# Projection: the second norm's scale taken from the first's variance, and the turned copies split around the gates

**Trace summary.** How to read it: one execution, slowest core, us unless ns; L and a number is a source line. 1 busy time by engine, 2 the same in 40 slices (tenths; PEclk the granted TensorE clock), 3 DMA queues, 4 the chain that set the end, 5 groups by cost and what they waited for, 6 DMA issues and landing times. The chain is left out here.

```text
span 2394.8 us, 36822 instructions
## 1 busy us (share of the span) xinstructions
PE 2054.6 (86%) x11830; PEld 1107.1 (46%) x11831; DVE 1151.2 (48%) x2166; ACT 1502.5 (63%) x1917; POOL 824.0 (34%) x654
## 2 busy tenths in 40 slices
PE   4766732689999999999999995999985999999993
PEld 2444421223232322222222222667563888888882
DVE  5887755776534324123211111366654555555556
ACT  2455432489999999999999993222321444444444
POOL 2342322443312111101100001243323777777774
PEclk9888865699999999999999997999996999999996
DMA  3243445766664445424332213112102333333234
GB/s 85 70 103 85 111 115 153 170 182 152 162 149 110 101 110 126 113 70 103 83 79 65 71 40 102 44 48 67 36 27 65 92 92 92 92 92 92 92 92 153
DMA packets 132063, 232.65 MB, mean 97 GB/s; under 512 B 27378, under 2 KB 51186, under 8 KB 131955
## 3 DMA queue, kind: packets, MB, share of 16 engines
q1 hardware_dynamic: 108626, 174.01, 27.6%
q0 software_dynamic: 19104, 48.81, 8.0%
q10 hardware_dynamic: 4224, 8.39, 0.9%
HBM read 164.01 MB, written 67.11 MB: 97 GB/s over the span
## 5 line engine op out<-in xcount | busy, mean ns | idle before, releaser
L813 ACT ACTIVATE ex<-ps_s 128x1024 f32<-128x1024 f32 (+3 forms) x1152 | 984.7, 1128 | 85.5 <-DVE ps_s L917 79.1
L831 PE MATMUL ps_s<-qs,ks 48*128 48x512 f32 (+3 forms) x2304 | 503.9, 481 | 108.0 <-DMA ks<-rows_scratch 55.0
L846 PE MATMUL ps_o<-ex,vx 128*32 128x512 f32 (+3 forms) x4608 | 587.1, 582 | 0.4 <-ACT ex L813 0.4
L831 PEld LDWEIGHTS ps_s<-qs,ks 48*128 48x128 f32 x2304 | 216.0, 188 | 676.4 <-ACT ex L813 487.7
L917 DVE TENSOR_TENSOR ps_s<-ps_s,causal 128x256 f32<-128x256 f32 x256 | 101.8, 429 | 644.2 <-PE ps_s L831 644.2
L1713 DVE SCALAR_TENSOR_TENSOR y<-ps_yy,comb,y 128x256 f32 x480 | 199.2, 478 | 153.0 <-issue 149.3
L1645 POOL TENSOR_TENSOR wl<-raw,wh 128x768 fp32r<-128x768 f32 x122 | 226.1, 1853 | 25.0 <-ACT wh L1620 25.0
L1651 POOL TENSOR_TENSOR hlo<-hh,hhi 128x512 fp32r<-128x512 f32 x120 | 156.5, 1304 | 142.7 <-ACT hhi L1631 142.7
L1627 ACT ACTIVATE sg<-ps_g 128x512 f32<-128x512 f32 x120 | 71.9, 599 | 184.8 <-PE ps_u L1665 184.8
L846 PEld LDWEIGHTS ps_o<-ex,vx 128*32 128x32 f32 x4608 | 91.7, 109 | 136.5 <-issue 120.7
L1665 PE MATMUL ps_yy<-wh,hhi 128*128 128x256 f32 x480 | 136.4, 284 | 4.9 <-issue 4.5
(11 more groups left out here) (201 smaller groups left out, 2995.1 us busy)
## 6 DMA issues: line engine op xcount, KB each, us to landing
ks<-rows_scratch SPq DMA_DIRECT2D x288, 192.0 KB, 3.8
raw<-in_experts_w SPq DMA_DIRECT2D x122, 384.0 KB, 3.0
unit_in<-unit_scratch POOLq DMA_DIRECT2D x14, 1280.0 KB, 13.3
rows_scratch<-high POOLq DMA_DIRECT2D x56, 256.0 KB, 6.0
qs<-rows_scratch SPq DMA_DIRECT2D x64, 192.0 KB, 4.0
unit_scratch<-qkt ACTq DMA_DIRECT2D x8, 1024.0 KB, 4.2
att_scratch<-att_out SPq DMA_DIRECT2D x32, 256.0 KB, 3.9
rows_scratch<-low POOLq DMA_DIRECT2D x28, 256.0 KB, 6.5
```

The lines of the kernel that those rows point to most:

```text
L813: s.activation(ex[step % ERING][:, 2 * p:2 * p + 2, off:], ps_s[u % SRING][:, :, off:], ACT.Exp, scale=DH ** -0.5 / QSCALE).then_inc(s_ex, 1)
L831: ins = t_.matmul(ps_s[u % SRING][:, i, off:], ks[s % KRING][lo:lo + SROWS, p, j * P:(j + 1) * P], qs[n % 2][lo:lo + SROWS, p, off:], star ...
L846: ins = t_.matmul(ps_o[n % 2][h * VW:(h + 1) * VW, off:], vx[:, kb, head, :], ex[step % ERING][:, h, off:], start=opens(step), stop=closes ...
```

**Old kernel.**

| | before |
|---|---|
| median of 3 runs | 2394.78 us (2394.2 to 2396.65) |
| the profiled execution | 2396.89 us, its span 2394.8 us |
| PE (TensorE matmul) busy | 2054.6 us, 86% |
| DVE (VectorE) busy | 1151.2 us, 48% |
| ACT (ScalarE) busy | 1502.5 us, 63% |
| POOL (GpSimd) busy | 824.0 us, 34% |
| first instruction of the second stage (a load) | 345.26 us |
| last stage's first load | 2364.03 us |

**Task.**

```python
def _layernorm(x, eps=1e-05):                # no gain, no bias
    return (x - mean(x)) / sqrt(var(x) + eps)

x0 = _layernorm(x)                           # outer norm; x0 is also the residual
xn = _layernorm(x0) * ln1_g + ln1_b          # the attention block's own norm
q, k = l2norm(xn @ Wq, per head), l2norm(xn @ Wk, per head)
v = xn @ Wv
clock = softplus(xn @ clock_w + clock_b)     # 16 heads
q, k = rope(q), rope(k)
gj = -softplus(xn @ gate_w + gate_b)
gcp = exp(clip(cumsum(gj, axis=rows), -60, 50))
p = xn @ p_w + p_b                           # with its running maximum
...                                          # attention, MLP, experts
out = x2 + _layernorm(y)                     # the last stage
```

**Modification.**

- The second norm has no statistics of its own. Its mean is taken as zero, and its variance as that of the first norm times the square of the first's scale. GpSimd works that out in four small operations more, and then scales all four tiles of x0 in one product.
- The turning back of a chunk's q and k is split: tiles 0 and 1 come right after the q and k matmuls of the next chunk, tiles 2 and 3 after its clock matmuls, and the clock's turn after its value matmuls. On ScalarE the copies follow: tiles 0 and 1 after the squares, 2 and 3 after Ln, the clock after the value copies.
- Gate matmuls go ahead of those of the clock, and the square root ahead of the clock's copies.
- Two tiles of values share a bank and a copy; the clock's bias goes in first, once a bank.
- In the last stage two loads at most are under way at a time, with two semaphores instead of eight.

```diff
--- before.py
+++ after.py
@@ -68,8 +68,9 @@
 
 
     LN_STEPS = 2
-    DVE_STEPS = 2 * LN_STEPS + 7 + KT
-    USES = 2 + 2 * KT + TPC
+    DVE_STEPS = LN_STEPS + 7 + KT
+    VTILES = 2
+    USES = 2 + 2 * KT + TPC // VTILES
     GW = KT * CH + TPC * H
     BACK = TPC + 1
     with ExitStack() as ctx:
@@ -101,6 +102,8 @@
         mv = sb("mv", [P, TPC, 2])
         veps = sb("veps", [P, TPC])
         rstd = sb("rstd", [P, TPC])
+        var2 = sb("var2", [P, TPC])
+        rstd2 = sb("rstd2", [P, TPC])
         xnt = sb("xnt", [P, KT, CH])
         ssq = sb("ssq", [P, TPC, 2 * H])
         nrm = sb("nrm", [P, TPC, 2 * H])
@@ -131,6 +134,9 @@
         s_var = sem("p1_var")
         s_veps = sem("p1_veps")
         s_rstd = sem("p1_rstd")
+        s_var2 = sem("p1_var2")
+        s_veps2 = sem("p1_veps2")
+        s_rstd2 = sem("p1_rstd2")
         s_x0 = sem("p1_x0")
         s_x0out = sem("p1_x0out")
         s_xn = sem("p1_xn")
@@ -229,10 +235,14 @@
             v.memset(epst[:, :], EPS).then_inc(s_dve, 1)
             v.memset(carry[:, :], 0.0).then_inc(s_dve, 1)
 
-            def layernorm(st, c, src, out, nth, out_sem):
-
+            def first_norm(st, c):
+                dve.wait_ge(s_x, 16 * (c + 1))
+
+                dve.wait_ge(s_x0out, 16 * c)
+                dve.wait_ge(s_rstd2, c)
+                dve.wait_ge(s_xn, c)
                 for t in range(TPC):
-                    ins = v.bn_stats(stats[:, t, :], src[:, t, :])
+                    ins = v.bn_stats(stats[:, t, :], xin[:, t, :])
                 st.step(ins)
                 st.done()
 
@@ -240,24 +250,11 @@
                 for t in range(TPC):
                     ins = v.bn_aggr(mv[:, t, :], stats[:, t, :])
                 ins.then_inc(s_var, 1)
-                dve.wait_ge(s_rstd, 2 * c + nth)
+                dve.wait_ge(s_rstd, c + 1)
                 for t in range(TPC):
-                    ins = v.tensor_scalar(out[:, t, :], src[:, t, :], mv[:, t, 0:1], rstd[:, t:t + 1],
+                    ins = v.tensor_scalar(x0[:, t, :], xin[:, t, :], mv[:, t, 0:1], rstd[:, t:t + 1],
                                           ALU.subtract, ALU.mult)
-                ins.then_inc(out_sem, 1)
-
-            def first_norm(st, c):
-                dve.wait_ge(s_x, 16 * (c + 1))
-
-                dve.wait_ge(s_x0out, 16 * c)
-                dve.wait_ge(s_xn, c)
-                layernorm(st, c, xin, x0, 1, s_x0)
-
-            def second_norm(st, c):
-                dve.wait_ge(s_x0, c + 1)
-
-                dve.wait_ge(s_xt, c)
-                layernorm(st, c, x0, xn, 2, s_xn)
+                ins.then_inc(s_x0, 1)
 
             def by_head(x):
                 return x.rearrange("p t (h d) -> p (t h) d", d=DH)
@@ -266,7 +263,7 @@
                 return x[:, :, :].rearrange("p t (h a) -> p (t h) a", a=1).to_broadcast([P, TPC * 2 * H, DH])
 
             def body(c, before, after):
-                st = Steps(dve, s_dve, c * DVE_STEPS + 4 + 2 * LN_STEPS)
+                st = Steps(dve, s_dve, c * DVE_STEPS + 4 + LN_STEPS)
 
                 def step(ins):
                     st.step(ins)
@@ -280,8 +277,6 @@
                 dve.wait_ge(s_wr, USES * c + KT)
                 v.tensor_reduce(keep["pmax"][:, :, bass.ds(c, 1)].rearrange("p m a -> p (m a)"), px[:, :, :], AX.X,
                                 ALU.max).then_inc(s_pmax, 1)
-                if after:
-                    second_norm(st, c + 1)
                 dve.wait_ge(s_nrm, c + 1)
                 step(v.tensor_scalar(nrm[:, :, :], nrm[:, :, :], 1e-12, None, ALU.max))
                 step(v.reciprocal(rnrm[:, :, :], nrm[:, :, :]))
@@ -324,7 +319,6 @@
 
             st = Steps(dve, s_dve, 4)
             first_norm(st, 0)
-            second_norm(st, 0)
             dve.wait_ge(s_const, 16 * NLOADS)
             chunks(dve, body)
 
@@ -333,16 +327,35 @@
             g = nc.gpsimd
             pool.wait_ge(s_dve, 4)
 
-            def root(nth):
-                pool.wait_ge(s_var, nth + 1)
+            def roots(c):
+
+
+                pool.wait_ge(s_var, c + 1)
                 g.tensor_tensor(veps[:, :], mv[:, :, 1], epst[:, :], ALU.add).then_inc(s_veps, 1)
-                pool.wait_ge(s_veps, nth + 1)
+                pool.wait_ge(s_veps, c + 1)
+                pool.wait_ge(s_x0, c)
                 g.tensor_tensor(rstd[:, :], veps[:, :], neghalf[:, :], ALU.pow).then_inc(s_rstd, 1)
+                pool.wait_ge(s_rstd, c + 1)
+                g.tensor_tensor(var2[:, :], mv[:, :, 1], rstd[:, :], ALU.mult).then_inc(s_var2, 1)
+                pool.wait_ge(s_var2, 2 * c + 1)
+                g.tensor_tensor(var2[:, :], var2[:, :], rstd[:, :], ALU.mult).then_inc(s_var2, 1)
+                pool.wait_ge(s_var2, 2 * c + 2)
+                g.tensor_tensor(veps[:, :], var2[:, :], epst[:, :], ALU.add).then_inc(s_veps2, 1)
+                pool.wait_ge(s_veps2, c + 1)
+                g.tensor_tensor(rstd2[:, :], veps[:, :], neghalf[:, :], ALU.pow).then_inc(s_rstd2, 1)
+
+            def second_norm(c):
+                pool.wait_ge(s_x0, c + 1)
+                pool.wait_ge(s_rstd2, c + 1)
+                pool.wait_ge(s_xt, c)
+                g.tensor_tensor(xn[:, :, :], x0[:, :, :],
+                                rstd2[:, :].rearrange("p (t a) -> p t a", a=1).to_broadcast([P, TPC, D]),
+                                ALU.mult).then_inc(s_xn, 1)
 
             def body(c, before, after):
                 if after:
-                    root(2 * (c + 1))
-                    root(2 * (c + 1) + 1)
+                    roots(c + 1)
+                    second_norm(c + 1)
 
                 pool.wait_ge(s_qkn, c + 1)
 
@@ -356,8 +369,8 @@
                                               rot[:, :, :, i].to_broadcast([P, 2 * H, DH // 2]), ALU.mult)
                 ins.then_inc(s_rs, 1)
 
-            root(0)
-            root(1)
+            roots(0)
+            second_norm(0)
             for half in range(2):
                 g.memset(keep["vx"][:, half * NT // 2:(half + 1) * NT // 2, :, DH:], 1.0).then_inc(s_ones, 1)
             pool.wait_ge(s_const, 16 * NLOADS)
@@ -366,7 +379,6 @@
         @block.scalar
         def _(act):
             s = nc.scalar
-            act.wait_ge(s_const, 16 * NLOADS)
 
             def turned_in(c):
 
@@ -378,18 +390,20 @@
                                        scale=g1[:, m:m + 1])
                 ins.then_inc(s_xnt, 1)
 
-            def turned_back(c):
-
-                act.wait_ge(s_qktout, 16 * c)
-                for t in range(TPC):
+            def turned_back(c, part):
+                if part == 0:
+                    act.wait_ge(s_qktout, 16 * c)
+                for t in range(2 * part, 2 * part + 2):
                     act.wait_ge(s_rt, BACK * c + t + 1)
                     s.activation(qkt[:, :, t * P:(t + 1) * P], ps_xt[:, t % 2, :].rearrange("p (m n) -> p m n", n=P),
                                  ACT.Copy).then_inc(s_qkt, 1)
+
+            def turned_clock(c):
+                act.wait_ge(s_qkt, BACK * c + TPC)
+                act.dma_start(qkt_dram[bass.ds(c, 1)].rearrange("a p m n -> p (a m) n"), qkt[:, :, :]).then_inc(s_qktout, 16)
                 act.wait_ge(s_clkout, 16 * c)
                 act.wait_ge(s_rt, BACK * (c + 1))
                 s.activation(clkt[:, :], ps_xt[0:H, 0, :], ACT.Copy).then_inc(s_qkt, 1)
-                act.wait_ge(s_qkt, BACK * c + TPC)
-                act.dma_start(qkt_dram[bass.ds(c, 1)].rearrange("a p m n -> p (a m) n"), qkt[:, :, :]).then_inc(s_qktout, 16)
 
             def gates(c):
                 act.wait_ge(s_gclip, c + 1)
@@ -409,23 +423,25 @@
                     act.wait_ge(s_qk, TPC * c + t + 1)
                     s.activation(sq[:, t, :], ps_qk[:, t, :], ACT.Square).then_inc(s_sq, 1)
 
+                if before:
+                    turned_back(c - 1, 0)
                 act.wait_ge(s_softclk, c)
+                for m in range(KT):
+                    use = KT + m
+                    act.wait_ge(s_w, USES * c + use + 1)
+                    s.activation(gx[:, m * CH:(m + 1) * CH], ps_w[:, use % 2, :], ACT.Identity,
+                                 bias=gpb[:, m:m + 1]).then_inc(s_wr, 1)
+
+                act.wait_ge(s_qkn, c)
+                act.wait_ge(s_ssq, c + 1)
+                s.activation(nrm[:, :, :], ssq[:, :, :], ACT.Sqrt).then_inc(s_nrm, 1)
                 for i in range(2):
-                    use = KT + i
+                    use = 2 * KT + i
                     act.wait_ge(s_w, USES * c + use + 1)
                     lo = KT * CH + i * 2 * H
                     s.activation(gx[:, lo:lo + 2 * H], ps_w[:, use % 2, 0:2 * H], ACT.Copy).then_inc(s_wr, 1)
-                for m in range(KT):
-                    use = 2 + KT + m
-                    act.wait_ge(s_w, USES * c + use + 1)
-                    s.activation(gx[:, m * CH:(m + 1) * CH], ps_w[:, use % 2, :], ACT.Identity,
-                                 bias=gpb[:, m:m + 1]).then_inc(s_wr, 1)
```

(77 more changed lines are left out.)

**Forecast.** The prediction took the projection's chunk interval as the pace, limited by the loop through the load of x. Intervals -31, head -5 and last stage +2 summed to -34 us: 2360 us, 8 in 10 between 2348 and 2376.

**Outcome.** Run time went down by 1.8%.

The changed kernel takes 2351.84 us (median of 4 runs, 2351.28 to 2354.18) beside 2395.72 us of the kernel before on the same chip (2394.2 to 2400.7): a ratio of 0.9819, with a 95% interval from 0.9804 to 0.9833, or some 44 us less. The profiled execution's own time is 2351.37 us.

What follows compares the result with a forecast made beforehand.

Steps and rivals of the forecast that it cites:

- With the split, the next chunk starts 31 to 32 us after its own.: Projection: ScalarE empties two turned blocks after the squares, so TensorE runs on without its 8.94 us wait; before, intervals were 37.3 us.
- A second loop limits that: Projection: next load of x follows the clock's store; norm, squares and 11 us of ScalarE follow it: 32 us, with queueing 33.
- Forecast 32.5 to 33 us: Projection: time from one chunk's first matmul to the next's, taken from the loop through the load of x; 37.3 before.
- The term of -31 us for the intervals: Projection: saving claimed over seven chunk intervals, each falling from 37.3 us to 32.5 to 33.
- the two double-width copies: Projection, ScalarE: value copies that, with two turned copies, the clock's copy and the turn, alone follow Ln; no separate size.
- The head: Start of the kernel: GpSimd's product goes ahead of its memsets, which slowed VectorE's scaled rows to 7.98 us; -5 us.
- The tail: End of the projection: last gate's Exp stands behind two copies, +2.5 us, against a shorter last chunk; about 0.
- The last stage, +2: Last stage: two loads at a time instead of all eight queued at once cost perhaps 2 us.
- The norm was called off the path: Projection, VectorE: the removed second norm was said to lie off the path, so no gain was counted.
- The slower outcome, 2402 us: GpSimd's work or the late-load norm holds the turn-in over 5 us more per chunk than freed, slower last loads; slower 0.03.

**Why the prediction was right or wrong.**

The forecast of 2360 us, 34 us faster, was right in direction, and the 2351.84 us measured lie within its range of 2348 to 2376; of its reasons two fell, and that the interval came out near its forecast is luck in part.

**The main cause.** The time went from the projection's seven intervals: 36.4 of the 45.3 us between the two traces. What carries them is the new order around the gates: gate matmuls ahead of the clock's (whose bias is now added once a bank), and the square root with its table load ahead of the clock's copies and Abs. With that order alone put back as before, all else changed, the kernel took 2388.63 us beside 2396.18 of the kernel before on that chip, a ratio of 0.9968 where the whole change has 0.9819; the seven intervals took 260.2 us, as the 260.8 of the kernel before, and not 224.4. No other part, undone alone, left the intervals as long: they took 241.3 us with one tile of values a bank, 235.5 without the split and 231.4 with the norm on VectorE. The pieces of the order (matmuls, root, bias) were not put back one by one. The parts do not add up one by one: undone singly, the order costs 36 us by the ratios, the pairing of the values 14, the norm 7 and the split 4, together 61 of 44, since each sets what the others can save.

**"With the split, the next chunk starts 31 to 32 us after its own."** The prediction gave the gain to the split of the turned copies, which frees TensorE from a wait of 8.94 us in each chunk. As the reason of the gain that step failed. With the copies put together again alone, TensorE stood 6.79 us in each chunk, yet the kernel took 2358.53 us, ratio 0.9834: the split is worth 4 us by the ratios, whose intervals overlap, and in the traces 11.1 us of the seven intervals and 7.8 us by the end of the projection, where the forecast had 31. The reason is what happens ahead of the saving. Beside that run, a long interval of the changed kernel saves 4.2 us behind Exp (13.24 to 9.09) and loses 3.6 ahead of Abs (16.92 to 20.54): 0.9 us for the early turn of two tiles, and 2.7 as the chunk's first matmuls take 6.44 us and not 3.70, at a lower granted clock. And with the old order around the gates the split, with the paired values and the norm beside it, is worth nothing in a steady chunk: against the kernel before, 4.6 us are saved behind Exp (13.71 to 9.08), and ahead of Abs the chunk becomes 4.6 us longer (18.22 to 22.81). Of these, 0.9 us are the early turn itself (181.73 to 182.60 us on TensorE); the rest is TensorE's clock, as the first matmuls take 5.70 us and not 3.70, and the gate's 5.40 and not 3.70.

**What the order is worth.** Old against new, split in place: the clock matmuls ahead of the gate's cost 3.4 us on the way to Abs, and the root between Abs and Exp 1.6 us; in the new order 2.2 us of root and clock copies stand ahead of Abs, beside clock matmuls that now run at the same time. That is 2.8 us, by the rows. With the copies together, where the granted clock was full in these matmuls, the new order measured 2.9: 1.3 ahead of Abs (18.22 to 16.92) and 1.6 from Abs to Exp (4.05 to 2.42). The low clock in the gate's matmuls is 1.8 more (5.40 beside 3.60). Together 4.6, of a difference of 4.7 between 37.50 and the 32.81 us that five intervals of the changed kernel have in the mean. The prediction gave this order no worth of its own; whether its 31 to 32 us held some of it, its words do not show.

ScalarE's table load takes 1.28 us in its row, and the next operation begins 0.02 us later. The Trainium skill, in "ScalarE: Activation LUTs", section "What ACT_TABLE_LOAD costs", gives about 1283 ns for the load and 1380 ns more of drain. The trace agrees on the load; it shows no drain of that length here, as the load itself starts 0.01 us behind the copy before it, so one switch costs 1.3 us in this chain.

**"A second loop limits that": the load of x behind the clock's store.** This step failed too. With the load issued ahead of that store the statistics waited for no load from the third chunk on, and the kernel took 2353.65 us, ratio 0.9816: no change. VectorE's wait for the load, 2.04 us in a chunk before, is 0.64 us in the changed kernel and off the path.

**The interval.** Forecast 32.5 to 33 us; the seven have a mean of 32.05 us, 32.81 without the first and second. That the number came out close is luck, as the loop it was taken from does not set the pace: the order of the work needs 30.0 us, and a low clock adds the rest. A long interval of 33.63 us holds 2.7 us more in the first matmuls (6.44 beside 3.70) and 0.9 in the turn (1.97 beside 1.09), which leaves 30.0; a short one of 31.39 us holds 1.4 more (5.08), which leaves 30.0 too. In such a short interval it is the value matmuls that are slow (5.31 us beside 3.62), and TensorE's wait behind them is shorter by as much (1.65 beside 3.34), so that costs nothing. With the value matmuls run twice, one chunk had a mean granted clock of 0.99, and its interval was 30.0 us.

**The size.** The term of -31 us for the intervals measured -36.4. The first interval fell by 6.1 us (33.66 to 27.60, from copy to copy), more than the 4.4 us (31 / 7) taken for each, and the second by 6.7 (39.33 to 32.62, from first matmul to first matmul); the five others fell by 4.7 in the mean. In the first, nothing is turned back: one tile of values a bank, put back alone, made it 31.2 us, and the kernel 2366.3 us, as two of four tiles then wait for a bank behind Ln; the old order around the gates, put back alone, made it 33.9 us. The prediction had the two double-width copies but did not price them.

**The smaller terms.** The head was forecast at -5 us and measured -5.95; with the norm back on VectorE alone the first turned-in copy came 5.8 us later, and the kernel took 2362.84 us. The tail, about 0, measured +0.3. The last stage, +2, measured nothing: 31.17 us from its first load to the end, beside 31.21 with all eight loads issued at once. Two at a time keep up. The norm was called off the path: so in the steady chunks, but put back it held TensorE for 4.24 us in the second chunk. The -3.1 us in the unchanged middle stages were not forecast, and nothing in the runs ties them to the change: kernels with the same code there differ by 4.2 us. The slower outcome, 2402 us, does not follow from its own condition: 5 us more in each of seven intervals would be 35 us, or about 2427 us with the head's -5 and the last stage's +2.

**What to carry to other kernels.**

When a change moves several things, price each by its own undoing, in the rows and, where possible, on the chip: here the part that removed the largest visible wait (8.94 us in each chunk) was worth 4 us of 44 when undone, and a change of order, at a place where TensorE showed no wait, 36. The parts overlap, so such prices do not add up. The wait that was removed shortened the loop only as far as TensorE's clock stayed up on what followed; read the granted clock and the duration of the same matmuls before and after, not only the waits. With two banks that one engine empties late, fill each bank whole before that engine goes away: here four half-full banks of values cost 14 us more than two full ones, by the ratios.

**What the runs showed of the hardware.**

TensorE's granted clock fell in places where it had not stood still. With the copies split and the clock's 16-column matmuls ahead of the gate's, the gate's 512-column matmuls behind them ran at a mean granted clock of 0.68 and took 5.40 us. TensorE had been busy without a gap for 16.7 us before (169.3 to 186.0), the last 11 of them at a granted clock of 1.00. In the kernel before, in the same order but without the early turn, they took 3.70 us. Whether the early turn is what brings the clock down was not tried by itself. In the changed kernel the low stretch moves from chunk to chunk, so that its intervals are now 31.4 us, now 33.6 to 33.9.

Repeating 16 value matmuls in a waiting time, 3.5 us more work in each chunk, made the kernel faster (2347.08 us beside 2351.84, ratio 0.9789 beside 0.9819), though it brought the next chunk's first matmuls to full speed in two chunks only. What would hold the clock up in all of them was not tried.

VectorE's scaling of four tiles took 7.98 us beside GpSimd's memsets and 1.38 us in a loop chunk without them. The first tile alone took 7.02 us, from 14.80 to 21.82; the memsets ran from 14.71 to 21.67. The Trainium skill, in "GPSIMD Engine Reference", section "1. Specifications", says that GpSimd's path to the on-chip memory is shared with VectorE and that some VectorE instructions contend for it; the trace agrees with these two durations. GpSimd's own product over the same tiles took 1.89 us.
